# Score tiles of two quads in one step, the maxima turned between them

### What does this kernel compute?

```python
scores = jnp.einsum('bhid,bhjd->bhij', qh, kh)
rel = jnp.clip(pos[None, :] - pos[:, None], -K, K) + K        # K = 64
bias_r = jnp.einsum('bhid,rd->bhir', qh, rel_pe)
bias = jnp.take_along_axis(bias_r, jnp.broadcast_to(rel[None, None], (b, h, l, l)), axis=-1)
attn = jax.nn.softmax(scores + bias, axis=-1)
out = jnp.einsum('bhij,bhjd->bhid', attn, vh)
...
x = x + s * g        # s: attention, g: silu of the mixture of experts
```

### What does the change do?

The three banks are filled in another order. Units 0 to 7 of a step make the second half of the score tiles of quad G+1, one in each unit; the maxima of that quad are put together on VectorE in unit 8 and turned in unit 10; units 8 to 15 make the first half of the score tiles of quad G+2, one in each unit. The seven bias groups of quad G+3 stand in units 8, 9 and 11 to 15, one in each. Since the first half of a quad's window is read half a step sooner, its reads go to the front of the SyncE queue's step, ahead of the operand loads. The projection of queries and keys moves from units 6 and 8 to 3 and 5, and its copies and splits by three units with it. In the steps that project, GpSimd stores the maxima after the third low part instead of before it. The diff, cut to its core:

```diff
-        def spread(counts, first):
-
-            ends = np.cumsum(counts)
-            return {first + i: list(range(int(e - n), int(e))) for i, (n, e) in enumerate(zip(counts, ends))}
-
-        S_AT = spread([2, 1, 2, 1, 2, 1, 2, 1, 2, 1, 1], 0)
-        MAX_AT, TURN_MAX_AT = 10, 11
-        E_AT = spread([1, 1, 2, 2, 1], 11)
+
+
+        HALF = HI // 2
+        FILL_AT = {un: [("S", HALF + un)] for un in range(2 * HALF)}
+        for un, kind, g, first in ((8, "E", 0, 0), (9, "E", 1, 0), (10, "M", 0, 1), (11, "E", 2, 1), (12, "E", 3, 0),
+                                   (13, "E", 4, 1), (14, "E", 5, 0), (15, "E", 6, 0)):
+            FILL_AT[un].insert(0 if first else 1, (kind, g))
+        FILL_ORDER = [fill for un in range(2 * HALF) for fill in FILL_AT[un]]
+        MAX_AT, TURN_MAX_AT = 8, 10
         E_SIZES = [3, 3, 2, 2, 2, 2, 2]
         E_ENDS = [int(n) for n in np.cumsum(E_SIZES)]
-
-        FILL_MAX, FILL_E = HI, HI + 1
-        FILLS = FILL_E + len(E_SIZES)
-        assert FILLS % 3 == 0 and E_ENDS[-1] == HI and max(E_SIZES) * NREL <= 512
+        assert len(FILL_ORDER) % 3 == 0 and E_ENDS[-1] == HI and max(E_SIZES) * NREL <= 512
+
+        def bank_of(fill):
+            return FB[FILL_ORDER.index(fill) % 3]
+
         PV_LAST_AT, OT_AT, TURN_AT, NORM_AT = 1, 2, 4, 5
         PV_AT = {7: 0, 10: 1, 13: 2}
 
         ITEM_X = [0, 1, 2]
-        QK_AT = {6: 0, 8: 1}
-        ITEM_AT = {7: [0], 9: [1], 11: [2]}
-        SPLIT_AT = {8: [0], 10: [1], 12: [2]}
+        QK_AT = {3: 0, 5: 1}
+        ITEM_AT = {4: [0], 6: [1], 8: [2]}
+        SPLIT_AT = {5: [0], 7: [1], 9: [2]}
+                self.p1_next = not after and not (last and qd >= 2) and not (first and qd < 2)
+        def scored(s, k):
+
+            if k < HI:
+                return (s.G + 1, s.p1q, s.p1b, k) if s.p1 else None
+            return (s.G + 2, s.next_q, s.next_b, k - HI) if s.p1_next else None
+            def read_rows(s, half):
+                q = (s.qd + 2) % NQ
+                sp.wait_ge(S(f"bias_out{half}"), 16 * (s.G + 3))
...
             def emit(s):
+                if s.rb:
+                    read_rows(s, 0)
                 if s.p0:
...
                 if s.rb:
-
-                    q = (s.qd + 2) % NQ
-                    for half in range(2):
...
+                    read_rows(s, 1)
...
-                        if c == 2 and s.p1:
-                            store_maxima(s)
                         split_low(s, c)
+                    if s.p1:
+                        store_maxima(s)
...
+            def scores(s, k):
+                quad = scored(s, k)
+                if quad is None:
+                    return
+                fill_read(s, ("S", k))
+                G, slot, b, un = quad
+                q, keys, bank = opsq[0:KROWS, slot], opsk[0:KROWS, slot], bank_of(("S", k))
...
+            def turn_maxima(s):
+                pe.wait_ge(S("mparts_done"), s.G + 2)
+                fill_read(s, ("M", 0))
+                pe.transpose(bank_of(("M", 0))[0:2 * HI, 0:P], mparts[:], ident[:]).then_inc(S("max_turned"), 1)
...
-                    if s.p1:
-                        for f in S_AT.get(un, []):
-                            scores(s, f)
-                    if un == TURN_MAX_AT and s.p1:
-
-                        pe.wait_ge(S("mparts_done"), s.G + 2)
-                        fill_read(s, FILL_MAX)
-                        pe.transpose(FB[FILL_MAX % 3][0:2 * HI, 0:P], mparts[:], ident[:]).then_inc(S("max_turned"), 1)
-                    if s.p0:
-                        for f in E_AT.get(un, []):
-                            bias(s, f)
+                    for kind, k in FILL_AT[un]:
+                        if kind == "S":
+                            scores(s, k)
+                        elif kind == "M" and s.p1:
+                            turn_maxima(s)
+                        elif kind == "E" and s.p0:
+                            bias(s, k)
...
+                G, slot, b, un = quad
+                bank = bank_of(("S", k))
                 if un % HALF == 0:
-                    dve.wait_ge(S(f"win{s.p1q}_{un // HALF}"), 48 * (s.p1b + 1))
-                dve.wait_ge(S("s_done"), HI * (s.G + 1) + un + 1)
-                wait(dve, S("max_done"), HI * (s.G + 1) + un - 1)
-                v.tensor_reduce(mrest[:, un:un + 1], FB[un % 3][:, EPITCH:L], AX.X, ALU.max)
-                v.tensor_tensor_reduce(dump[:, un % 2, 0:EPITCH], FB[un % 3][:, 0:EPITCH], win[:, s.p1q, window_at(un), 0:EPITCH],
+                    dve.wait_ge(S(f"win{slot}_{un // HALF}"), 48 * (b + 1))
+                dve.wait_ge(S("s_done"), HI * G + un + 1)
+                wait(dve, S("max_done"), HI * G + un - 1)
+                v.tensor_reduce(mrest[:, un:un + 1], bank[:, EPITCH:L], AX.X, ALU.max)
+                v.tensor_tensor_reduce(dump[:, un % 2, 0:EPITCH], bank[:, 0:EPITCH], win[:, slot, window_at(un), 0:EPITCH],
```

More of the change, by code:

```diff
@@ L278, in __init__ @@
                 self.p1b = b + (qd + 1) // NQ
+                self.next_q, self.next_b = (qd + 2) % NQ, b + (qd + 2) // NQ
                 self.p0b = b + (qd + 3) // NQ
@@ L288, in __init__, with step_before, in_step @@
                 self.oproj = qd == 1 and not first and not is0
+        def scored(s, k):
+            if k < HI:
+                return (s.G + 1, s.p1q, s.p1b, k) if s.p1 else None
+            return (s.G + 2, s.next_q, s.next_b, k - HI) if s.p1_next else None
+        def step_before(s):
+            if not isinstance(s.b, int):
+                return None
+            b, qd = (s.b, s.qd - 1) if s.qd else (s.b - 1, NQ - 1)
+            return Step(b, qd, first=b < 0, last=b == NB - 1)
+        def in_step(s, fill):
+            kind, k = fill
+            return {"S": lambda: scored(s, k) is not None, "E": lambda: s.p0, "M": lambda: s.p1}[kind]()
         def bodies(eng, emit, between=()):
@@ L352, in build @@
         BIAS_RUNS = list(zero_runs(bias_d.rearrange("a b p c -> (a b p c)")))
-        HALF = HI // 2
         def joint(n):
@@ L419, in _ @@
             sp.wait_ge(S("bias_zeroed"), 16 * len(BIAS_RUNS))
+            def read_rows(s, half):
+                q = (s.qd + 2) % NQ
+                sp.wait_ge(S(f"bias_out{half}"), 16 * (s.G + 3))
+                n0, whole = half * HALF, HALF - 2
+                src = bass.AP(bias_d.tensor, bias_d[q % 2, n0, 0, 0:1].offset,
+                              [[EPITCH - 1, P], [P * EPITCH, whole], [1, EPITCH]])
+                sp.dma_start(win[:, q, half * whole:(half + 1) * whole], src).then_inc(S(f"win{q}_{half}"), 16)
+                w0 = 2 * whole + 2 * half
+                for lower in range(2):
+                    p0 = lower * CLIP
+                    src = bass.AP(bias_d.tensor, bias_d[q % 2, n0 + whole, 0, 0:1].offset + p0 * (EPITCH - 1) + lower * P,
+                                  [[EPITCH - 1, CLIP], [P * EPITCH, 2], [1, P]])
+                    sp.dma_start(win[p0:p0 + CLIP, q, w0:w0 + 2, lower * P:(lower + 1) * P], src).then_inc(S(f"win{q}_{half}"), 16)
             def emit(s):
+                if s.rb:
+                    read_rows(s, 0)
                 if s.p0:
@@ L735, in scores_T @@
                 mm.then_inc(S("st_done"), 1)
[L737 to L743, removed]
-                    if s.p1:
[L745 to L748, removed]
-                else:
-                    pe.wait_ge(S("e_done"), HI * (s.G + 3) + E_ENDS[f - FILL_E])
@@ L752, in scores, with fill_read @@
-            def scores(s, un):
-                fill_read(s, un)
-                q, k, bank = opsq[0:KROWS, s.p1q], opsk[0:KROWS, s.p1q], FB[un % 3]
+            def fill_read(s, fill):
+                at = FILL_ORDER.index(fill) - 3
+                while s is not None:
+                    if at < 0:
+                        at += len(FILL_ORDER)
+                        if isinstance(s.b, int):
+                            s = step_before(s)
+                            if s.b < -1:
+                                return
+                            back = 0
+                        else:
+                            back = 1
+                    else:
+                        back = 0
+                    kind, k = FILL_ORDER[at]
+                    if back or in_step(s, (kind, k)):
+                        break
+                    at -= 3
+                G = s.G - back
+                if kind == "S":
+                    pe.wait_ge(S("max_done"), HI * (G + 1) + k + 1)
+                elif kind == "M":
+                    pe.wait_ge(S("mrow_ev"), G + 2)
+                else:
+                    pe.wait_ge(S("e_done"), HI * (G + 3) + E_ENDS[k])
@@ L756, in scores @@
+            def scores(s, k):
+                quad = scored(s, k)
+                if quad is None:
+                    return
+                fill_read(s, ("S", k))
+                G, slot, b, un = quad
+                q, keys, bank = opsq[0:KROWS, slot], opsk[0:KROWS, slot], bank_of(("S", k))
```

(40 more changed lines are left out.)

### What did one profiled run look like?

One profiled execution on the slowest core, in us unless ns is written; L12 is line 12 of the kernel. 1 busy time (PEld: TensorE's weight loads), 2 busy tenths in 40 slices (PEclk: granted clock), 3 DMA queues, 4 the chain that ended last, 5 costly groups with the idle time before them and its releaser, 6 DMA issues.

```text
span 2286.9 us, 52472 instructions
## 1 busy us (share of the span) xinstructions
PE 1913.8 (84%) x13779; PEld 1230.5 (54%) x13781; DVE 1611.6 (70%) x5834; ACT 894.2 (39%) x1939; POOL 732.0 (32%) x1044
## 2 busy tenths in 40 slices
PE   5823899999999999998999899999997688887665
PEld 5711555555555555555555555555554566665443
DVE  4569888887888878887888888788873233334566
ACT  1100344444444444444444444444444333332222
POOL 2310122322223222232222332222322444445565
PEclk9985899999999999999999999999999899999899
DMA  7645988888888878888888889788872544446787
GB/s 238 208 165 138 256 217 242 239 238 218 234 234 239 238 218 237 227 239 219 226 226 237 231 229 239 205 233 237 230 186 88 170 128 130 127 132 182 235 254 235
DMA packets 504897, 480.47 MB, mean 210 GB/s; under 512 B 42912, under 2 KB 474288, under 8 KB 504768
## 3 DMA queue, kind: packets, MB, share of 16 engines
q1 hardware_dynamic: 448640, 407.95, 63.9%
q0 software_dynamic: 28448, 44.76, 7.1%
q10 hardware_dynamic: 27680, 26.52, 3.8%
HBM read 278.64 MB, written 199.89 MB: 209 GB/s over the span
## 4 chain that ended last, share of the span: by engine, by line
PE 43%; issue 28%; DVE 13%; DMA 8%; POOL 3%; SPq 2%; ACT 1%; DVEq 1%; ACTq 0%; POOLq 0%
PE bank L784 6%; PE bank L891 6%; PE bank L758 5%; PE bank L730 5%; DMA xT<-xn_cols 4%; DVE dump L1285 4%; PE bank L902 3%; DMA opsq<-mrow 3%; PE bank L842 2%; PE bank L683 2%; PE bank L883 2%; PE bank L734 2%; PE bank L733 2%; PE bank L816 2%; DVE mrest L1284 2%
## 5 line engine op out<-in xcount | busy, mean ns | idle before, releaser
L1032 ACT ACTIVATE probs<-bank 128x512 f32<-128x512 f32 x1024 | 607.2, 597 | 815.4 <-PE bank L734 801.5
L1284 DVE TENSOR_REDUCE mrest<-bank 128x1 f32<-128x256 f32 x1024 | 431.1, 421 | 195.1 <-PE bank L758 163.9
L1285 DVE CUSTOM_DVE_ANT_0 dump<-bank,arena 128x256 bf16<-128x256 f32 x1024 | 424.8, 415 | 0.0
L758 PE MATMUL bank<-opsk,opsq 96*128 96x128 bf16 (+4 forms) x3072 | 374.7, 263 | 25.2 <-DVE mwin L1285 22.4
L730 PE MATMUL bank<-ident,arena 128*128 128x128 f32 x1536 | 353.0, 284 | 0.9 <-ACT probs L1032 0.9
L1297 DVE SCALAR_TENSOR_TENSOR bias_sb<-tri,bank 128x129 f32<-128x129 f32 x1024 | 286.5, 348 | 60.9 <-PE bank L773 60.8
L567 POOL TENSOR_TENSOR parts<-x,parts 128x512 bf16<-128x512 f32 x96 | 111.4, 1160 | 671.0 <-DVE parts L1308 670.7
L730 PEld LDWEIGHTS bank<-ident,arena 128*128 128x128 f32 x1536 | 193.0, 142 | 206.3 <-issue 110.5
L758 PEld LDWEIGHTS bank<-opsk,opsq 96*128 96x128 bf16 (+1 forms) x3072 | 195.2, 102 | 194.9 <-issue 106.5
L733 PE MATMUL bank<-opsq,opsk 98*128 98x64 bf16 (+3 forms) x1024 | 281.7, 275 | 0.0
L734 PE MATMUL bank<-opsq,opsk 98*128 98x448 bf16 (+3 forms) x1024 | 280.4, 274 | 0.0
(11 more groups left out here) (145 smaller groups left out, 2789.9 us busy)
## 6 DMA issues: line engine op xcount, KB each, us to landing
arena<-bias_rows SPq DMA_DIRECT2D x128, 768.0 KB, 9.1
bias_rows<-bias_sb SPq DMA_DIRECT2D x128, 516.0 KB, 5.7
opsk<-qk_parts SPq DMA_DIRECT2D x128, 384.0 KB, 7.9
qk_parts<-parts SPq DMA_DIRECT2D x96, 384.0 KB
qk_parts<-parts SPq DMA_DIRECT2D x96, 256.0 KB
opsq<-qk_parts SPq DMA_DIRECT2D x64, 384.0 KB, 6.9
expert_out<-arena SPq DMA_DIRECT2D x144, 128.0 KB
arena<-bias_rows SPq DMA_DIRECT2D x256, 64.0 KB, 8.9
```

The source lines that it names most:

```text
L758: mm = pe.matmul(bank[to, c0:c0 + m], q[:, h, rows], k[:, X, h, j0:j0 + m], start=True, stop=True)
L1032: a.activation(probs[:, J % 2, h], ST[un % 2][:, :], ACT.Exp).then_inc(S("exp_done"), 1)
L1284: v.tensor_reduce(mrest[:, un:un + 1], FB[un % 3][:, EPITCH:L], AX.X, ALU.max)
L1285: v.tensor_tensor_reduce(dump[:, un % 2, 0:EPITCH], FB[un % 3][:, 0:EPITCH], win[:, s.p1q, window_at(un), 0:EPITCH], 1.0, -3.4028234663852 ...
```

### What were the times without the change?

| | |
|---|---|
| time, median of 3 runs | 2308.03 us (2304.14 to 2327.06) |
| profiled execution, time | 2288.54 us |
| profiled execution, span | 2286.9 us |
| TensorE matmul busy | 1913.8 us (84%) |
| VectorE busy | 1611.6 us (70%) |
| ScalarE busy | 894.2 us (39%) |
| GpSimd busy | 732.0 us (32%) |
| mean DMA rate | 210 GB/s |

### What was expected?

TensorE was taken as the pacing engine of the attention stage, 368 of 400 us busy. Waits of 106 us removed over 61 steps, less 30 us for operands, net about 70 us, gave 2238 us, range 2180 to 2312.

### Did it help?

The kernel now needs 13.0% more time.

| | before | after |
|---|---|---|
| time, median | 2306.09 us (4 runs) | 2610.81 us (4 runs, 2602.23 to 2620.43) |
| ratio, 95% interval | | 1.1303 (1.122 to 1.1387) |
| span of the profiled execution | 2286.9 us | 2618.8 us |
| TensorE matmul busy | 1913.8 us | 2069.3 us |
| TensorE idle (span less busy) | 373.1 us | 549.5 us |

The change made the kernel 13% slower. Between the two profiled executions (2288.54 and 2620.43 us) the span grew by 331.9 us: 176.4 us of it is idle time of TensorE, and 155.5 us is the same matmuls taking longer. The first lines to read are those of the page after for the busy time, the granted clock in 40 slices, and two costly groups (busy us, mean ns of one | idle before, releaser). L812 is the bias matmul, L823 the weighing of the values.

The account below looks back on a forecast made before the run.

Parts of the forecast that it names:

- What the change would remove: Attention stage: TensorE's waits for bias-bank reads, maxima's rows and score tiles, 1.73 us a step, 106 us over 61 steps.
- the rows' part: Next step's first score tile waiting for the maxima's rows from DMA, 29.8 us in 50 steps; the earlier transpose should cover it.
- The operand wait: Bias groups at unit 8: loads queued behind the window half cost about 1 us in half of the steps, 30 us.
- The way to the other side: Late operands and windows stop TensorE 2.5 us at unit 8 each step: 150 us for 106, about 2350 us; slower 0.15.

### Why was the prediction wrong?

The forecast was 2238 us, about 3% faster; the kernel became 13% slower. The main cause is that the bias groups need the operands of a new quad by unit 8 of a step, three units sooner than before, and that the reads of the first half of a window, needed half a step sooner, stand ahead of them in the queue. The bias groups stood 217.5 us for operands over the whole execution (17.8 us before the change), between 400 and 1600 us up to 6.5 us at a time, and the granted clock of that stretch fell from 0.99 to 0.88. With the bias matmuls fed from operands that had been loaded a step before, and so with the bias of another quad, but with every instruction and transfer in place, the kernel took 2439.86 us instead of 2610.81 us, 56% of the loss back.

The second cause is the earlier projection. Taken back one after the other, the bias groups in their old units gave 116.5 us (2610.81 to 2494.3 us) and the projection in its old units 129.0 us (to 2365.31 us); the 59.2 us left to the 2306.09 us of before stay with the two halves of score tiles, the earlier window reads and the earlier turn of the maxima. These shares hold for this order: the projection in its old units together with loaded operands was not tried.

- **What the change would remove.** The forecast took 1.73 us per step for the waits on bias copies, maxima's rows and score tiles, and counted on all of it. After the change the same places hold 25.2 + 11.8 + 5.3 = 42.3 us in 40.5 steps, 1.0 us per step. This does not show a gain, because while TensorE stands for operands VectorE and DMA can catch up: with the operands loaded in advance the same places held 75.2 + 15.9 + 10.2 = 101.3 us in 45.5 steps, 2.2 us per step. In the kernel with bias groups and projection in their old units, the rows' part came true (29.8 us before, no longer among the waits), but the waits for VectorE were 79.8 us in 48 steps instead of 56.6 us in 50.
- **The operand wait: the step that failed.** The forecast saw that the bias groups would need their operands at unit 8 with the window half ahead of them in the queue, and called it 1 us in half of the steps, 30 us. Measured were 128.3 us in 40.5 steps between 400 and 1600 us, 34 stops of 3.8 us or 3.2 us per step; over the whole execution the wait grew by about 200 us. Both sides of its small difference (11.6 us to land, 11 us to unit 8) were off. In one step read from the trace the operands landed 14.9 us after unit 0, since the SyncE queue first stored a bias half and issued the window reads and began with the operands 4.7 us into the step; and TensorE was ready for the bias group after 9.3 us. A difference of two large estimates was used as if it were a measurement.
- **The term that was missing: the clock.** The forecast kept TensorE's work at 22.1 us per step. It became 25.0 us: 155.5 us of the span's growth are the same matmuls at a lower granted clock, 0.88 between 400 and 1600 us instead of 0.99. In one step read from the trace TensorE stood 5.7 us for operands, and the next 4 us of matmuls ran at 0.50.
- **The other term that was missing: the projection.** That it came three units earlier was not priced at all. With the bias groups already back in their old units, moving the projection back as well, with its copies, its splits and GpSimd's store of the maxima, took the time from 2494.3 to 2365.31 us. With it early, TensorE waits for the projection's input (20.0 us between 400 and 1600 us) and for maxima that VectorE makes behind the projection's splits (27.7 us at their transpose); neither wait is left with it late. How the 129 us divide between these two and the clock was not separated; only moving two of the splits later made it worse (2481.27 instead of 2439.86 us, both with bias matmuls on operands loaded a step before).
- **Queue order.** With the operand loads ahead of the window again the kernel stayed at 2613.79 us (one run): between 400 and 1600 us the operand wait fell from 128.3 to 21.3 us, and VectorE stood 84.9 us for the window instead of 8.8 us.
- **The way to the other side.** The forecast's rival, operands and windows late enough to stop TensorE 2.5 us at unit 8 of each step, happened as far as the operands go (3.2 us), while VectorE stood only 8.8 us in all for the window. Its 2350 us left out the clock and the projection.
- **What the halves are worth.** With bias groups and projection where they were, and with the window reads at the front of the queue and the maxima turned in unit 10 as after the change, the halves of score tiles took 2365.31 us, 2.6% slower than before (1.9 to 3.3%). Idle time per step is as before, 1.9 us, and the matmuls take 1.0 us per step longer at a clock of 0.95 to 0.97. By busy time times granted clock, 23.1 x 0.97 = 22.4 us against 22.1 x 0.99 = 21.9 us before, the clock explains only about half of it; the rest, and why the clock is lower at equal idle time, stays open.

### What carries over to other kernels?

When work is moved ahead in a step, list each transfer that it needs, find its issue and landing in the timeline of one step, and set that against the time at which the new, faster order will reach the work; where the two are within a few microseconds, count a stop, not a margin. On TensorE, price a long stop at its own length plus the matmuls behind it at half clock (here 4 us of them behind a stop of 5.7 us). If two inputs are both needed early, changing their order in the queue can move the wait from one to the other (2613.79 us against 2610.81 us here); what helped was to need one of them later (2494.3 us).

### What did the runs show that was not expected?

A VectorE cast of 128x16 elements took 174 to 176 ns in all 64 steps of the kernel before, and 628 ns on average after the change. In a step that projects it can now fall beside a GpSimd subtraction. These lines of the timeline show one, in the kernel whose bias matmuls were fed from operands loaded a step before:

```profile
1008.79 0.43 DVE L1351 CAST parts<-x 128x512 bf16<-128x512 f32 x1
...
1009.29 1.15 POOL L588 TENSOR_TENSOR parts<-x,parts 128x512 bf16<-128x512 f32 x1 [1.71 <-DVE parts L1351]
1009.33 1.14 DVE L1378 CAST mhigh<-mwin 128x16 bf16<-128x16 f32 x1
...
1011.79 0.34 PE L815 MATMUL bank<-rel_ops,opsq 96*128 96x129 bf16 x3 [2.57 <-DVE mwin L1328]
```

The cast began 0.04 us after the subtraction and ended 0.03 us after it, and TensorE stood 2.57 us, up to 1011.79, for what VectorE did behind the cast. The Trainium skill, "SBUF — State Buffer", section "SBUF: two separate sides", calls the port pair that GpSimd shares with certain VectorE instructions, such as those in a 2-port mode, an exclusive lock, on which the later one fully blocks. The 1.14 us agree; in which mode the cast ran the trace does not show. When two of the splits were moved two units later in that kernel, all 64 casts took 174 to 176 ns again, and the time was 2481.27 us instead of 2439.86 us, so taking this microsecond of VectorE away in that manner did not make the kernel faster.

The low clock also followed a shorter stop. After these 2.57 us TensorE had no other long stop, yet the stretches behind it, with the columns that end in granted clock, DMA share and GB/s, are at half clock for over 9 us:

```profile
1001.00:1008.90 7.90, 7.90 (x61) 4.98 (x60) 5.98 (x20) 3.98 (x8) 1.16 (x1) 1.00 1.07 256
1008.90:1011.80 2.90, 0.33 (x6) 0.10 (x3) 2.62 (x9) 1.04 (x2) 1.15 (x1) 1.00 1.11 354
1011.80:1013.70 1.90, 1.51 (x11) 0.82 (x11) 1.90 (x9) 0.73 (x2) 0.00 (x0) 0.75 0.99 346
1013.70:1022.90 9.20, 9.20 (x46) 3.93 (x46) 6.34 (x23) 1.79 (x3) 6.04 (x13) 0.50 0.50 150
```

In the kernel before, waits of up to 2.7 us for the maxima's rows had left the clock of the stage at 0.99. The length of a stop alone does not tell what it costs in clock.
